# A two-block transformer kernel: experts two rounds ahead, attention banks regrouped, q laid out by its product, the router in halves

## The chip, the cores and the metric

The kernel runs on one core of a Trainium2 chip. The metric is device microseconds (us) from one execution, lower is better. The core has five engines that this text names: TensorE (PE: matrix products and transposes into eight PSUM banks), VectorE (DVE), ScalarE (ACT), GpSimd (POOL) and SyncE (SP, which only issues transfers). Each runs its own instructions strictly in the order written, and the engines meet through semaphores that are written out by hand. Transfers are issued by SP and POOL, each on a queue of its own, and are carried by 16 DMA engines.

## The reference, cut to what matters

Two residual blocks over 1,024 tokens (two batches of 512) of width 256. The change touches the first.

```python
xn = _layernorm(x)
x = x + _L0_attn_ref(xn, ...) + _L0_ffn_ref(xn, ...)     # block 0
xn = _layernorm(x)
x = x + _L1_attn_ref(xn, ...) + _L1_ffn_ref(xn, ...)     # block 1

# _L0_attn_ref: 128 heads, one q and one key a token; only the 32 largest and 32 smallest keys are used
attn_top = softmax(q[..., None] * top_keys[:, :, None, :]); attn_bot = softmax(q[..., None] * bot_keys[:, :, None, :])
out = where(q > 0, attn_top @ top_vals, attn_bot @ bot_vals) @ Wo.T

# _L0_ffn_ref: 64 experts of width 176, 6 a token, at most 128 tokens an expert, plus a shared expert of width 352
gate_vals, idx = top_k(softmax(xf @ gate_w.T), 6)
h = silu(xe @ w1.T) * (xe @ w3.T);  ye = h @ w2.T         # for each expert, over its 128 slots
out = sum of gate * ye over a token's experts  +  shared expert
```

## The kernel before

**Head.** Tokens are normalised and transposed, then multiplied with the router's weights (bank 6), and with the weights of keys, values and q. VectorE finds each token's six experts with max-of-eight steps and builds a key for each (token, expert); TensorE turns these keys so that an expert is a row, ScalarE copies them out of PSUM, and VectorE sorts each row in 16 steps (L1024 to L1027). Two transposes and a few steps (L1032 to L1038) give the token list of every expert, `sidx`. GpSimd splits v into three bf16 parts, scales the router's scores and computes part of the shared expert; TensorE's six pairs of shared products (`shared_up`) all stand ahead of the experts. q is copied in a positive and a negated half into `q32`, stored to memory and loaded again by 64 small transfers from SP's queue (L480), which put heads on the partitions where the attention wants them.

**Expert loop** (e = 0 to 63). GpSimd gathers 128 token rows (L605, into four slots), TensorE transposes them (`tokens_T`, bank 0), ScalarE copies (L798), TensorE multiplies with w1 and w3 (`up`, bank 1), ScalarE takes tanh (L803), VectorE two steps (`hidden`, L1109 and L1112), TensorE transposes (`hidden_T`, L1519), ScalarE copies (L807), TensorE multiplies with w2 (`down`, bank 3), ScalarE scales by the gate (L814), GpSimd adds the rows to a sum in memory (L612), waiting for the add two experts before. Weights come in a ring of four slots; SP issues those of expert e + 4 when down(e) is done. In round e TensorE does tokens_T(e+1), attention steps, hidden_T(e), up(e+1), down(e), so it is one expert ahead.

**Attention in the loop.** From round `START` = 15 a group of four-times-eight heads is done every three rounds (16 groups, i is the round within a group): i = 0 logits in four banks (L1551), exps on ScalarE (L819), i = 2 the weighted sum into bank 6 (L1563), VectorE's copy (L1117), in the next group's i = 0 four transposes back into bank 6 (L1570) and nine VectorE steps that read that bank (`normalise`, L1140 to L1148). The largest and smallest keys with their positions are searched by VectorE in rounds fixed by the table `SEARCH_AT`; the positions go to memory, come back spread over all partitions (L493, 1 MB for each batch and side), become one-hot rows (L1096), and TensorE picks the values with them (`values`, 96 small bf16 products a visit), which ScalarE copies (L793). `VALUES_AT`, `OT_AT` and so on say in which round each step stands. `ternary` steps of block 1's weights fill VectorE in rounds 28 to 43.

## Time and profile before

| | |
|---|---|
| runs | 544.05, 547.74, 551.38 us, median 547.74 |
| the profiled execution | 545.79 us; its span 543.4 |
| busy of the span | PE 84%, DVE 56%, POOL 50%, ACT 44% |
| chain that ended last | PE 54%, DVE 16%, ACT 11%, DMA 5%, POOL 5% |
| moved | 73.76 MB, 136 GB/s over the span |

Busy is an average over stages that differ. What a stage costs is read from the time between two marks, and what ends its waits from the list of waits. In the rows below a line such as L814 is a line of the kernel, `x8` the number of instructions merged in a row, the bracket the idle time ahead of them and what ended it. A matmul in f32 shows as two records.

### The profile page before, as it was taken

To read this page: it belongs to the slowest core of one execution; us is meant where nothing else is said; L and a number is where in the kernel's file an instruction comes from. 1 tells how busy PE (TensorE), PEld (TensorE's weight loads), DVE (VectorE), ACT (ScalarE), POOL (GpSimd) and SP (SyncE) were. 2 spreads that over 40 slices of the span, in tenths; PEclk is the share of its full clock that TensorE was granted. 3 is DMA by queue.
4 is the path that set the end of the run, shared out by engine and by line. 5 is a ranking of instruction groups with operands and counts; after the bars stand their busy time and mean duration, and the time that the engine had idled before them with its cause. 6 is when DMAs were issued, how large, how long until landed. Compare 5 with 4: busy or idle time off the path is not lost.

```text
span 543.4 us, 8149 instructions
## 1 busy us (share of the span) xinstructions
PE 455.3 (84%) x2752; PEld 290.2 (53%) x2752; DVE 306.8 (56%) x840; ACT 238.0 (44%) x652; POOL 273.9 (50%) x252
## 2 busy tenths in 40 slices
PE   3989695877798888888888888886889799899957
PEld 1764253555555556455566555555334666555636
DVE  5379243664444544667653334344669857676674
ACT  2155321431454554655554545550670843433322
POOL 4069523774376654665655555650543033365654
PEclk9999967997899999999999999999799799979898
DMA  8905227989469875588867767847000000000002
GB/s 300 388 14 185 61 63 179 248 222 291 115 166 326 230 181 139 153 208 196 203 170 182 186 181 181 211 74 264 20 1 0 0 2 1 1 1 2 2 1 77
DMA packets 39768, 73.76 MB, mean 136 GB/s; under 512 B 6672, under 2 KB 20848, under 8 KB 39088
## 3 DMA queue, kind: packets, MB, share of 16 engines
q1 hardware_dynamic: 26832, 52.01, 29.5%
q0 software_dynamic: 12896, 21.24, 19.7%
q8 instruction: 22, 0.36, 0.3%
q14 instruction: 18, 0.15, 0.1%
HBM read 58.87 MB, written 14.35 MB: 135 GB/s over the span
## 4 chain that ended last, share of the span: by engine, by line
PE 54%; DVE 16%; ACT 11%; issue 8%; DMA 5%; POOL 5%; DVEq 0%; POOLq 0%; ACTq 0%
PE ps L1395 31%; PE ps L1551 4%; PE ps L1709 3%; PE ps L1728 3%; PE ps L1563 3%; ACT big L819 3%; PE ps L1519 3%; PE ps L1400 2%; DMA routed<-big 2%; POOL big L605 2%; POOL routed L612 2%; DVE big L1264 2%; DVE big L1250 2%; DMA big<-tok_tab,big 2%; DVE big L1109 1%
## 5 line engine op out<-in xcount | busy, mean ns | idle before, releaser
L1395 PE MATMUL ps<-big 128*128 128x32 bf16 (+6 forms) x1168 | 234.6, 353 | 13.7 <-DMA big<-in_w 6.3
L1395 PEld LDWEIGHTS ps<-big 128*128 128x128 f32 (+3 forms) x1168 | 160.0, 166 | 71.3 <-issue 24.2
L605 POOL DMA_INDIRECT big<-tok_tab,big x64 | 64.2, 1003 | 110.8 <-ACT big L814 102.4
L612 POOL DMA_INDIRECT routed<-big x64 | 102.5, 1601 | 26.9 <-issue 19.9
L1109 DVE SCALAR_TENSOR_TENSOR big<-big,ps 128x176 f32<-128x176 f32 x64 | 21.6, 337 | 139.3 <-ACT big L803 139.1
L807 ACT ACTIVATE big<-ps 88x256 f32<-88x256 f32 x64 | 24.3, 380 | 71.2 <-PE ps L1519 71.2
L1395 PE MATMUL ps<-xnT,big 128*128 128x512 f32 (+1 forms) x104 | 49.8, 635 | 1.8 <-ACT xnT L725 0.9
L798 ACT ACTIVATE big<-ps 128x256 f32<-128x256 f32 x64 | 24.6, 384 | 43.3 <-PE ps L1400 42.8
L803 ACT ACTIVATE big<-ps 128x176 f32<-128x176 f32 x64 | 20.5, 320 | 40.6 <-PE ps L1395 40.6
L1519 PE MATMUL ps<-cst,big 128*88 128x128 f32 x128 | 26.9, 293 | 11.0 <-ACT big L798 9.0
L1400 PE MATMUL ps<-cst,big 128*128 128x128 f32 x144 | 28.8, 284 | 7.0 <-DMA big<-tok_tab,big 6.8
L1395 PEld LDWEIGHTS ps<-xnT,big 128*128 128x128 f32 (+1 forms) x104 | 20.4, 202 | 26.8 <-issue 25.1
L819 ACT ACTIVATE big<-ps 128x512 f32<-128x512 f32 x64 | 34.2, 588 | 0.0
L814 ACT ACTIVATE big<-ps,big 128x256 f32<-128x256 f32 x64 | 30.1, 470 | 2.2 <-PE ps L1395 1.8
L1519 PEld LDWEIGHTS ps<-cst,big 128*88 128x88 f32 x128 | 11.8, 128 | 35.4 <-issue 20.4
L1400 PEld LDWEIGHTS ps<-cst,big 128*128 128x128 f32 x144 | 20.7, 147 | 17.6 <-DMA big<-tok_tab,big 5.3
L1709 PE MATMUL ps<-big 32*128 32x512 f32 x128 | 25.0, 665 | 4.9 <-DVE big L1372 4.9
L1395 PE MATMUL ps<-big,xnT 128*128 128x256 f32 (+1 forms) x96 | 24.2, 415 | 5.9 <-ACT xnT L947 5.3
L1563 PE MATMUL ps<-big 128*32 128x512 f32 x128 | 17.0, 601 | 14.1 <-DVE big L1148 14.0
L1551 PE MATMUL ps<-big 32*128 32x512 f32 x128 | 25.1, 637 | 2.8 <-ACT big L793 2.7
L1372 DVE TENSOR_TENSOR big<-ps,big 128x512 f32<-128x512 f32 x32 | 21.2, 676 | 9.7 <-PE ps L1709 9.5
L1400 PE MATMUL ps<-cst,xn 128*128 128x128 f32 x48 | 11.0, 358 | 17.4 <-DVE xn L987 15.1
(188 smaller groups left out, 659.6 us busy)
## 6 DMA issues: line engine op xcount, KB each, us to landing
big<-in_w SPq DMA_DIRECT2D x64, 352.0 KB
big<-in_w SPq DMA_DIRECT2D x64, 160.0 KB
big<-idx_dram SPq DMA_DIRECT2D x4, 1024.0 KB, 8.5
routed<-big POOLq DMA_DIRECT2D x2, 1152.0 KB
big<-routed SPq DMA_DIRECT2D x4, 512.0 KB, 5.9
tok_tab<-xn SPq DMA_DIRECT2D x1, 1280.0 KB, 5.1
big<-in_w_rkvgo SPq DMA_DIRECT2D x1, 1280.0 KB, 8.0
xs<-in_x SPq DMA_DIRECT2D x2, 512.0 KB, 4.1
```

The costliest lines, as they stand in the source:

```text
L605: nc.gpsimd.indirect_dma_start(xe[:, e % SLOTS, :], None, tok_tab, bass.IndirectOffsetOnAxis(ap=sidx[:, e:e + 1], axis=0))\
L612: nc.gpsimd.indirect_dma_start(routed[e % 2], bass.IndirectOffsetOnAxis(ap=sidx[:, e:e + 1], axis=0), ye[:, e % SLOTS, :], None, compute_o ...
L798: nc.scalar.activation(xeT[:, e % 2, :, :], PS[0][:, 0:D].rearrange("p (c n) -> p c n", c=DC), ACT.Copy).then_inc(s_xeT, 1)
L814: nc.scalar.activation(ye[:, e % SLOTS, :], PS[3][:, 0:D], ACT.Copy, scale=xe[:, e % SLOTS, D + e:D + e + 1]).then_inc(s_y, 1)
L819: nc.scalar.activation(ex[:, c, :], l_bank[c][:, :], ACT.Exp).then_inc(s_ex, 1)
L1109: nc.vector.scalar_tensor_tensor(ge[:, u, :], th[:, u, :], 1.0, PS[1][:, 0:INTER], ALU.add, ALU.mult).then_inc(s_ge, 1)
L1395: last = nc.tensor.matmul(o, w, m, start=(n == 0), stop=(n == len(pairs) - 1))
L1400: last = nc.tensor.transpose(bank[:, c * P:(c + 1) * P], src[:, c * P:(c + 1) * P], ident)
L1519: last = nc.tensor.transpose(hT_bank(e)[:, c * P:(c + 1) * P], hm[:, e % 2, c * IC:(c + 1) * IC], ident)
L1551: nc.tensor.matmul(l_bank[c][:, :], sk[rows, b, k // 4, 4 * (k % 4):4 * (k % 4) + 4, :].rearrange("p i n -> p (i n)"), qs[rows, b, k // 4, ...
L1563: last = nc.tensor.matmul(PS[6][32 * c:32 * c + 32, :], vps[:, c, :], ex[:, c, :], start=True, stop=True, skip_group_check=True)
L1709: nc.tensor.matmul(PS[q][:, :], kT[rows, f, tok(t)], rhead[rows, f, :, tok(t)], start=True, stop=True).then_inc(s_a1p, 1)
```

## The change

- **Rounds.** Up products alternate between banks 1 and 7 and stand two experts ahead; tokens are transposed three ahead, after the up product; down goes to bank 2. Gathers have six slots. Weights of up and down have semaphores of their own: up's slot is free after the up product. TensorE, ScalarE and VectorE change their order in a round accordingly.
- **Attention.** Logits take banks 3 to 6, all four started together once the natural-order copy of the group before is done. The weighted sum goes back into bank 3, natural order into bank 4, both in round i = 2, and ScalarE copies the latter out, so that `normalise` reads SBUF.
- **q.** GpSimd copies Wq with its columns in the attention's order (eight small copies); four products then give q in place, and one Relu with a sign per partition makes both halves. The store and the 64 loads are gone.
- **Router and sort.** Router products stand between the transposes, in two halves of four tiles and two banks; the top-8 steps work on raw logits, half by half; the sort reads its first row from PSUM; VectorE makes the reversed copy. Shift and exp are off the way to the sort.
- **One-hot rows** are spread in quarters (eight transfers of 512 KB for four of 1 MB), one a round. Values of batch 1 come in four visits, at rounds 26, 29, 32 and 35.
- **Shared expert.** Two of six pairs move into rounds 2 and 4; all hidden steps are VectorE's, none GpSimd's.

```diff
-SEARCH_AT = ([n // 3 for n in range(SEARCHES)], [9 + n // 3 if n < 18 else 15 + (n - 18) // 2 for n in range(SEARCHES)])
+SEARCH_AT = ([-1] * 6 + [0, 1] + [2 + n // 3 for n in range(14)], [8 + n // 2 for n in range(SEARCHES)])
-VALUES_AT = ((13, 14), (26, 29))
+VALUES_AT = ((12, 12, 14, 14), (26, 29, 32, 35))
+SHARED_UP_AT = (2, 4)
...
-        l_bank = (PS[2], PS[4], PS[5], PS[7])
-        v_bank_of = ((PS[6], PS[7]), (PS[5], PS[7]))
+        up_bank = (PS[1], PS[7])
+        l_bank = (PS[3], PS[4], PS[5], PS[6])
+        val_bank = ((PS[3], PS[4], PS[5], PS[6]), (PS[5], PS[5], PS[5], PS[5]))
...
-            sp.wait_ge(s_q32, B)
-            sp.dma_start(q_dram.rearrange("s h n -> h s n"), q32).then_inc(s_qst, 16)
-            for side in range(2):
-                for k in range(4):
-                    for a in range(Q4):
-                        for b in range(B):
-                            sp.dma_start(qs[first::RG, b, :, :], q_v[side, k, a, :, b, :, :]).then_inc(s_qsl, 16)
...
+            pool.wait_ge(s_wqkg, 32)
+            for c in range(DC):
+                for x in range(2):
+                    for side in range(2):
+                        last = nc.gpsimd.tensor_copy(places[:, side, :, :, :], heads)
...
+            xnT_copies(0, range(6))
+            router_logits(0)
+            xnT_copies(0, range(6, NT))
+            router_exp(0)
+            router_logits(1)
...
+            def natural_copy(a):
+                act.wait_ge(s_natp, a + 1)
+                nc.scalar.activation(avT, l_bank[1][:, :], ACT.Copy).then_inc(s_nat, 1)
...
+                if attends and i == 2:
+                    natural_copy(a)
                 scale_out(e)
+                if attends and i == 2 and a < NG - 1:
+                    place_values(a + 1)
...
             def logits(a):
+                if a:
+                    pe.wait_ge(s_nat, a)
+                if e - 1 in VALUES_AT[1]:
+                    pe.wait_ge(s_ev, 5 + VALUES_AT[1].index(e - 1))
...
             def weighted(a):
-                if a:
-                    pe.wait_ge(s_nrm, NORM * a)
...
                 hidden_T(e)
-                if e + 1 < E:
-                    up(e + 1)
+                if e + 2 < E:
+                    up(e + 2)
+                if e + 3 < E:
+                    tokens_T(e + 3)
+                if attends and i == 2:
+                    to_natural(a)
                 down(e)
```

SP's queue behind the token table. `tok_tab` is the table that gathers read, `in_w` the experts' weights; the semaphores in brackets are those waited for. Before:

```order
L469 DMA tok_tab<-xn 128x8x320 [waits gate_steps]
L472 DMA q_dram<-big 128x2x1024 [waits q_halves_copied]
L480 DMA big<-q_dram 4x2x512 [waits q_stored]
L480 DMA big<-q_dram 4x2x512 x63
L458 DMA big<-in_w 128x704 [waits y_in_psum]
L460 DMA big<-in_w 80x512
```

Of the change, the same place:

```order
L479 DMA tok_tab<-xn 128x8x320 [waits gate_steps]
L463 DMA big<-in_w 128x704 [waits h_in_psum] x3
L469 DMA big<-in_w 80x512 [waits y_in_psum]
```

The store of q and its 64 loads no longer stand between the token table and expert 4's weights, whose up part (128x704) now waits for the up product of expert 0 and not for its down product.

TensorE in a round with logits (round 18, group 1). Before, L1551 is the logits, L1519 hidden_T, L1395 up (352 columns) and down (256), L1400 tokens_T:

```order
L1551 MATMUL ps2<-big 128x512 [waits attn_exp_done]
L1551 MATMUL ps4<-big 128x512 [waits attn_exp_done]
L1551 MATMUL ps5<-big 128x512 [waits attn_exp_done]
L1551 MATMUL ps7<-big 128x512 [waits attn_exp_done]
L1519 MATMUL ps0<-cst,big 88x128 [waits xeT_copied,hidden_done]
L1519 MATMUL ps0<-cst,big 88x128
L1395 MATMUL ps1<-big 128x352 [waits xeT_copied,expert_weights3]
L1395 MATMUL ps1<-big 128x352
L1395 MATMUL ps3<-big 128x256 [waits y_scaled,hT_copied]
L1395 MATMUL ps3<-big 128x256
L1400 MATMUL ps0<-cst,big 128x128 [waits xe_gathered0]
L1400 MATMUL ps0<-cst,big 128x128
```

Of the change, a round with logits (round 21, group 2; round 18 has the same order), where L1624 is the logits, L1594 hidden_T, L1455 up and down, L1460 tokens_T:

```order
L1624 MATMUL ps3<-big 128x512 [waits attn_nat_copied]
L1624 MATMUL ps4<-big 128x512
L1624 MATMUL ps5<-big 128x512
L1624 MATMUL ps6<-big 128x512
L1594 MATMUL ps0<-cst,big 88x128 [waits xeT_copied,hidden_done]
L1594 MATMUL ps0<-cst,big 88x128
L1455 MATMUL ps7<-big 128x352 [waits xeT_copied,up_weights3]
L1455 MATMUL ps7<-big 128x352
L1460 MATMUL ps0<-cst,big 128x128 [waits hT_copied,xeT_copied,xe_gathered0]
L1460 MATMUL ps0<-cst,big 128x128
L1455 MATMUL ps2<-big 128x256 [waits y_scaled,hT_copied,down_weights1]
L1455 MATMUL ps2<-big 128x256
```

The logits have one wait in place of four, tokens_T stands between up and down and belongs to an expert two further on, and the up product is one expert further on, in the other of its two banks.

ScalarE around the first visit of batch 1's values, of the change (end of round 26, start of round 27): L843 copies natural order, L834 scales the expert's output, L852 places values for the next group, L813 copies the picked values, L839 is an exp of the logits, L827 the hidden copy:

```order
L843 ACTIVATE big<-ps4 128x512 [waits attn_nat_in_psum]
L834 ACTIVATE big<-ps2,big 128x256 [waits routed_added0,y_in_psum]
L852 ACTIVATE big<-big 32x2x4x2 [waits values_ready,attn_out_in_psum]
L852 ACTIVATE big<-big 32x2x4x2 x3
L813 ACTIVATE big<-ps5 32x128 [waits values_in_psum,values_ready]
L813 ACTIVATE big<-ps5 32x128 x3
L839 ACTIVATE big<-ps3 128x512 [waits attn_logits_in_psum]
L827 ACTIVATE big<-ps0 88x256 [waits hT_in_psum]
```

Before, the placing stood two rounds later, and the value copies came directly behind the scaling; natural order had no copy on ScalarE.

## Rows read from the trace of the kernel before

**Rows 1.** Timeline of ScalarE: start us, us, engine, line, operation, shapes, count, idle before
```profile
76.85 0.47 ACT L814 ACTIVATE big<-ps,big 128x256 f32<-128x256 f32 x1
...
146.76 0.47 ACT L814 ACTIVATE big<-ps,big 128x256 f32<-128x256 f32 x1
...
365.23 0.48 ACT L814 ACTIVATE big<-ps,big 128x256 f32<-128x256 f32 x1 [1.22 <-PE ps L1395]
```

**Rows 2.** Timeline of TensorE, a round in mid-stage: logits, hidden transpose, token transpose
```profile
245.38 1.14 PE L1551 MATMUL ps<-big 32*128 32x512 f32 x8
246.45 0.42 PE L1519 MATMUL ps<-cst,big 128*88 128x128 f32 x2
...
248.76 0.38 PE L1400 MATMUL ps<-cst,big 128*128 128x128 f32 x2
```

**Rows 3.** Windows: us, busy us (count) of each engine, granted clock, DMA share, GB/s
```profile
66.40:82.80 16.40, 14.54 (x45) 9.09 (x46) 6.66 (x19) 4.53 (x14) 5.58 (x6) 0.69 0.31 78
...
160.00:174.00 14.00, 12.60 (x76) 8.17 (x74) 7.35 (x26) 7.65 (x22) 8.35 (x7) 1.00 0.96 290
237.28:249.46 12.18, 10.48 (x56) 6.56 (x56) 8.48 (x29) 6.90 (x22) 7.78 (x6) 1.00 0.84 207
```

**Rows 4.** Waits of TensorE in 66.4:366: who waited for whom, us in total, times, longest
```profile
PE ps L1563 <- DVE big L1148: 14.0, 15, 1.1
PE ps L1519 <- ACT big L798: 9.0, 16, 0.6
PE ps L1400 <- DMA big<-tok_tab,big: 6.8, 3, 3.7
PE ps L1395 <- DMA big<-in_w: 6.3, 1, 6.3
PE ps L1551 <- ACT big L793: 2.7, 3, 1.9
```

**Rows 5.** Timeline of SP's queue: issues of q, then of expert 4's weights
```profile
47.46 35.27 SPq L480 DMA_DIRECT2D big<-q_dram  x64
82.78 0.44 SPq L458 DMA_DIRECT2D big<-in_w  x1
```

**Rows 6.** Timeline of TensorE: up and down early, late logits, up and down in mid-stage
```profile
71.84 4.26 PE L1395 MATMUL ps<-big 128*128 128x352 f32 x8
...
202.52 2.23 PE L1551 MATMUL ps<-big 32*128 32x512 f32 x4 [0.42 <-ACT big L793]
...
246.71 2.21 PE L1395 MATMUL ps<-big 128*128 128x352 f32 x8
```

**Rows 7.** Timeline of TensorE in the head: router products, four shared pairs
```profile
14.18 7.06 PE L1395 MATMUL ps<-big,xnT 128*128 128x64 f32 x32 [0.56 <-ACT xnT L725]
...
40.89 13.97 PE L1395 MATMUL ps<-xnT,big 128*128 128x512 f32 x32 [0.83 <-ACT big L754]
```

**Rows 8.** Timeline of VectorE in the head: first and last sort step, token lists
```profile
31.57 0.69 DVE L1025 MAX8 big<-big 128x8 f32<-128x512 f32 x1 [3.03 <-ACT big L743]
...
54.33 0.69 DVE L1025 MAX8 big<-big 128x8 f32<-128x512 f32 x1
...
62.01 0.22 DVE L1038 TENSOR_TENSOR big<-nat_tmp 128x64 int32<-128x64 f32 x1
```

**Rows 9.** Groups by line and shape, GpSimd: busy us, mean ns, idle before
```profile
L555 POOL CAST big<-big 128x1024 bf16<-128x1024 f32 x2 | 2.1, 1034 | 19.1 <-ACT big L732 19.1
...
L594 POOL TENSOR_TENSOR big<-big 128x64 f32<-128x64 f32 x4 | 1.1, 293 | 0.2
```

**Rows 10.** Timeline of ScalarE and TensorE: copies of values, placing, a visit of values
```profile
147.11 2.23 ACT L793 ACTIVATE big<-ps 32x128 f32<-32x128 f32 x8
...
155.59 0.89 ACT L826 ACTIVATE big<-big 32x16 f32<-32x16 f32 x4
...
212.44 3.08 PE L1395 MATMUL ps<-big 128*128 128x32 bf16 x96
```

**Rows 11.** Chain of waits in 98:110: start us, us, what
```profile
102.94 6.06 DMA routed<-big
```

More of the change, by code:

```diff
@@ L319, in block_kernel @@
         s_idx = sem("value_index_split")
-        s_idxst = [sem(f"value_index_stored{b}") for b in range(B)]
-        s_bidx = [sem(f"value_index_spread{i}") for i in range(2 * B)]
+        s_idxst = sem("value_index_stored")
+        s_bidx = [sem(f"value_index_spread{side}") for side in range(2)]
         s_vsp = sem("v_split_steps")
@@ L614, in routed_add @@
                   .then_inc(s_sc[e % 2], 16)
-            split_v(0)
+            for half in range(B):
+                shift(half)
             gates()
-            split_v(1)
-            for i in range(POOLED):
-                shared_hidden(i)
+            for b in range(B):
+                split_v(b)
             pool.wait_ge(s_abs, 2)
@@ new lines, in _ @@
+            note(nc.vector.memset(sc[:, :, E:E + 2], -3.0e38))
+            dve.wait_ge(s_x[0], 16)
+            ln_stats(0)
+            dve.wait_ge(s_x[1], 16)
+            for t in tiles_of(1):
+                note(nc.vector.bn_stats(stats[:, t, :], xs[:, t, :]))
+            dve.wait_ge(s_rstd, 1)
+            ln_tile(0, 0)
+            ln_tile(0, 1)
+            settle()
+            ln_aggregate(1)
+            ln_tile(0, 2)
+            ln_tile(0, 3)
+            dve.wait_ge(s_rstd, 2)
@@ L1019, in _ @@
+            for half in range(B):
+                top_experts(half)
+            dve.wait_ge(s_lge, B)
+            link(nc.vector.tensor_reduce(rsm[:, 0, :], se, AX, ALU.add))
             nc.vector.reciprocal(rsm[:, 1, :], rsm[:, 0, :]).then_inc(s_rsum, 1)
-            dve.wait_ge(s_skT, 1)
+            dve.wait_ge(s_skTp, 1)
             for r in range(CAP // 8):
                 c = slice(8 * r, 8 * r + 8)
-                link(nc.vector.max(slots[:, c], slotk))
+                row = slotk if r else PS[4][:, :]
+                link(nc.vector.max(slots[:, c], row))
@@ L1026, in _ @@
                 if r < CAP // 8 - 1:
-                    link(nc.vector.match_replace(slotk, slots[:, c], slotk, 0.0))
-            nc.vector.tensor_scalar(slots[:, 0:1], slots[:, 0:1], 0.0, None, ALU.add).then_inc(s_slots, 1)
+                    link(nc.vector.match_replace(slotk, slots[:, c], row, 0.0))
+            nc.vector.tensor_copy(slotr, slots[:, ::-1]).then_inc(s_slots, 1)
             dve.wait_ge(s_slotsTp, 1)
@@ L1175, in _ @@
             dve.wait_ge(s_tsum, 1)
+            shared_hidden(0)
+            for n in range(SEARCHES):
+                if SEARCH_AT[0][n] < 0:
+                    search(0, n)
             hidden(0)
@@ L1465, in _ @@
             pe.wait_ge(s_wsh, 16)
-            for i in range(4):
-                if i < 3:
-                    pe.wait_ge(*((s_qm, 2), (s_keys, B), (s_q32, B))[i])
-                shared_up(i)
+            shared_up(0)
+            shared_up(1)
+            pe.wait_ge(s_slots, 1)
+            for k, ranks in enumerate((slots, slotr)):
+                last = nc.tensor.transpose(PS[6][:, k * P:(k + 1) * P], ranks, ident)
+            last.then_inc(s_slotsTp, 1)
             pe.wait_ge(s_abs, 2)
@@ L1569, in to_natural @@
                 for t in range(TPB):
-                    last = nc.tensor.transpose(PS[6][:, tok(t)], avT[:, tok(t)], ident)
+                    last = nc.tensor.transpose(l_bank[1][:, tok(t)], avT[:, tok(t)], ident)
                 last.then_inc(s_natp, 1)
@@ L1613, in _ @@
                         keys_apart(b)
-                    for side in range(2):
-                        if e == VALUES_AT[b][side]:
-                            values(b, 2 * side)
-                            values(b, 2 * side + 1)
+                    for n in range(4):
+                        if e == VALUES_AT[b][n]:
+                            values(b, n)
                 hidden_T(e)
-                if e + 1 < E:
-                    up(e + 1)
+                if e + 2 < E:
+                    up(e + 2)
+                if e + 3 < E:
+                    tokens_T(e + 3)
+                if attends and i == 2:
+                    to_natural(a)
                 down(e)
```

452 lines of the change are left out of this document (241 added, 211 removed).

## The prediction

> **What bounds the kernel now.** I read the expert loop's marks first: ScalarE scales the output of expert 0 at 76.85 us, of expert 14 at 146.76 and of expert 63 at 365.23 [rows 1]. The profiled execution took 545.79 us, its span 543.4, so 2.4 lie outside. The program falls into a head (to 76.85), 14 rounds that carry few attention steps (69.9 us, 5.0 each), 49 rounds with all of them (218.5 us, 4.46 each), and 178.2 us of block 1 behind, which the change leaves alone.
>
> A round costs TensorE 2.69 us when nothing is waited for: hidden transpose at 246.45, up and down, tokens transposed until 248.76 + 0.38 [rows 2]. A group of three rounds with its attention steps (logits, weighted sum, return to natural order) takes 12.18 in mid-stage, as in the window 237.28:249.46, and TensorE is busy for 10.48 of it [rows 3]. The list of its waits names the rest: 14.0 us in 15 waits of the weighted sum for VectorE's last normalising step, which holds the same bank, and 9.0 us in 16 waits of the hidden transpose for ScalarE's token copy [rows 4]. Without them a group is 12.18 - 0.93 - 0.56 = 10.7. So this stage is TensorE's own work plus two short waits in each group, one from a shared bank, one from too little lead.
>
> The first 14 rounds are slow for other reasons. SyncE's queue shows 64 issues of q, 35.27 us long, and the first weights of expert 4 issued only behind them, at 82.78 [rows 5]; TensorE waits 6.3 us for those. Gathers cost 6.8 us in 3 waits [rows 4]. The granted clock was 0.69 in 66.4:82.8 [rows 3], a mixture of 1.2 and 2.4 GHz, and the same eight up and down pieces that take 2.21 us elsewhere took 4.26 [rows 6].
>
> **The change, part by part.**
>
> *Head.* The router's products now stand between the transposes; the block that ended at 21.24 [rows 7] ends at 20 to 21; I take 20.5. Before, 10.3 us passed to the first round of the sort at 31.57 [rows 8]: shift and exp, top-8 of both halves, keys and v ahead in TensorE's queue, and ScalarE's copy out of PSUM. Now the second half needs a copy (0.4), its top-8 steps (2.4, an estimate: half of the steps of both halves), four transposes (0.6) and hand-overs (0.3): the sort starts at 24.2. Its 16 rounds took 31.57 to 55.02 [rows 8], so it ends at 47.7. ScalarE's exp of half 0 now stands ahead of its copy of half 1 and waits for GpSimd, which first places the q weights by 8 copies of 64 elements a row. These are not in the trace: 0 from below, 1.0 each from a copy of 1,024 elements above; the nearest row, 64 elements, is 0.29 [rows 9]. At 0.29 they take 2.4 us, and GpSimd is free before the first half arrives; at 1.0 the sort starts some 3 us later.
>
> While the sort runs, TensorE has one v product, the keys (as large as one shared pair, 13.97 / 4 = 3.5), q twice that (7.0), four v products (3.6, estimated at half the columns of q), 16 transposes (2.2) and two shared pairs (7.0) [rows 7]: with 0.9 for the v product 24.2 us, and a wait of 0.9 for ScalarE's copies, so that the sorted slots are transposed at 49.3, not at 47.7. Indices follow 0.6 + 1.5 us later, at 51.5 against 62.23 [rows 8]. Two shared pairs (7.0) and ScalarE's three reads of the last (1.65) come ahead of the first tokens, at 58.8; the gather has landed by then. Until expert 0 is scaled TensorE then has two token transposes, each with a copy (1.4), two up products with a third token transpose between (2.8), hidden, up, tokens and down (2.7) and hand-overs (0.4): 7.3 us at full clock, so 66.1: **10.7 us saved** (7 if TensorE starts cold or GpSimd is late).
>
> *Rounds 1 to 14.* 64 q loads are gone from SyncE's queue, so weights of expert 4 are issued when round 0 frees their slot, and gathers run six ahead. TensorE then has 14 x 2.69 = 37.7, the two shared pairs moved in here 7.2, ScalarE's reads of them ahead of the next hidden copy 2 x 1.0, the keys product 1.1, values in two visits 2 x 3.08 [rows 10], 1.5 where eight value copies (2.23) delay a hidden copy, and 2 for one-hot rows that arrive late (0 to 5): 57.7 us, **12.2 saved**. At other limits: an expert moves its weights, tokens and sums in 0.84 x 12.18 / 3 = 3.4 us of all DMA engines [rows 3]; 14 of them and 2 MB of one-hot rows at 290 GB/s (7) make 55, a share of 0.95, and 0.96 is seen in 160:174.
>
> The one-hot rows now come as eight transfers of 512 KB, not four of 1,024. They lie beside weight traffic: in 160:174, where two of the large ones fall, TensorE waits for no transfer. I price this edit at nothing; without that cover each more transfer adds its own latency. The Trainium skill, DMA: Bandwidth & Descriptors, Bandwidth, says to batch towards 1 MiB, since a fixed cost of about 2 us falls on each DMA; by its fit four more would add 8 us, an estimate, if they stood one after the other on the path, and the sum would be 517.
>
> *Rounds 15 to 63.* The weighted sum goes to logits bank 0, which ScalarE has read long before, natural order to bank 1, and ScalarE copies it out, so no step of VectorE's normalising holds a bank: the 14.0 us go. Tokens are copied a round earlier, with the down product as cover: the 9.0 go, and the 2.7 on value copies [rows 4]. Logits were split where two of four banks came late: four together take 1.14 [rows 2], but there the first pair takes as long by itself and the second 2.23 [rows 6], so 2.2 us were lost beyond the wait, in two groups 4.4; all four now start together. Removed: 14.0 + 9.0 + 2.7 + 4.4 = 30.1.
>
> Added: the values of batch 1 come in four visits (26, 29, 32, 35), all in one bank that the next round's logits need, and ScalarE copies them behind the scaling (0.47), and behind the placing (0.89) that is now there too [rows 1, 10]. With 1.1 for four copies, the logits behind each visit wait 2.45 us: 9.8 in all. Before expert 15 the eight copies hold them for 2.6. Placing for group 0 waits for GpSimd's picking: 1.2. ScalarE's new copy (0.59) fills it to some 8.5 of 10.7 us; I leave 0.15 in each of 16 groups. Together 16.0. So 218.5 - 30.1 + 16.0 = 204.4, **14.1 saved**. If a late ScalarE cost 0.7 a group it would be 6.
>
> *Sum.* 545.8 - 10.7 - 12.2 - 14.1 = 508.8, **509 us**. The runs' median is 547.74, 2 us above the profiled one; I stay with the profiled sum.
>
> **The rivals.**
>
> *New waits cheaper:* if copies of the values end ahead of the logits, 9.8 come back: 499. For it: VectorE and GpSimd have room. Against: ScalarE's order is fixed, and its rows leave no slack there.
>
> *Cold or late start:* TensorE stands some 2 us before the first tokens and has gaps in round 0. Three slow rounds cost 2 us each in up and down alone, late one-hot rows 3 more: 518. The rows show the clock low after such a start [rows 3, 6]; but the gaps were longer there. The Trainium skill, TensorE: Matmul & The Clock Gate, Part 1, has the clock throttled by default and released by activity; the row at 71.84 agrees. By that rule a head that ends with TensorE standing would land here.
>
> *DMA engines become the bound:* if their share cannot pass the 0.84 of the steady groups, rounds 1 to 14 take 55 / 0.84 = 65 and the groups stay at 12.18, while 13.6 of new waits (9.8, 2.6, 1.2) stand against 7.1 of old ones removed (2.7, 4.4): 545.8 - 10.7 - 4.5 + 6.5 = 537. Against: 0.96 at 290 GB/s, without a wait, in 160:174 [rows 3].
>
> *No gain or slower:* each sum into memory waits for the one two experts before. The chain shows 6.06 us from issue to landing in a dense stretch [rows 11], a pace of 3.03 a round. If denser traffic makes it 9.2, rounds take 4.6 us, as now on average, and nothing but the head is left; from 9.6 up the kernel is slower than 546. Nothing in the trace shows a sum that late.
>
> *The lead brings nothing:* that would need TensorE waits of another kind; the list of waits excludes it for the mid-stage.
>
> **How the numbers follow.** Forecast (501 to 514) 0.50; cheaper waits (487 to 501) 0.18; cold or late start (514 to 526) 0.20; DMA-bound (526 to 541) 0.10; the sums' pace (over 541) 0.02. The range 493 to 526 leaves out nearly half of the cheap end and the last two, together 0.2. Around a median of 547.7, 2% (about what a measurement of this kernel can tell from no change) lies at 537, in the middle of the DMA case: faster 0.93, within 2% 0.05, slower 0.02.
>
> **What would show it.** Expert 0 scaled near 66 us, expert 14 near 124, expert 63 near 328; SyncE issuing expert 4's weights right after round 0's up product; lean groups at 10.7 to 11.0; waits of the weighted sum for VectorE gone; four waits of logits for value copies near 2.4 us each; DMA share over 0.9. Wrong if lean groups stay at 12, if gathers or weights head the list of waits, or if the granted clock stays low past round 3.

## The result, and the profile after

The changed kernel took **504.23 us** (median of 504.84, 505.60, 503.61 and 497.14), the kernel before 548.62 beside it on the same chip: a ratio of 0.913, 95% interval 0.898 to 0.928, faster. Ratios here and below leave out executions more than 1.5% above the fastest of the same kernel (504.84 and 505.60 of the changed one), so they are not always the quotients of the medians. Forecast were 509 and 493 to 526. The profiled execution took 504.84 us, its span 503.1.

The marks come first. Timeline of ScalarE of the changed kernel, the scaling of experts 0, 14 and 63 [rows 1]:

```profile
62.15 0.47 ACT L834 ACTIVATE big<-ps,big 128x256 f32<-128x256 f32 x1 [0.48 <-PE ps L1455]
...
124.73 0.47 ACT L834 ACTIVATE big<-ps,big 128x256 f32<-128x256 f32 x1 [0.48 <-PE ps L1455]
...
325.39 0.47 ACT L834 ACTIVATE big<-ps,big 128x256 f32<-128x256 f32 x1 [1.24 <-PE ps L1455]
```

| us | before | forecast | after | after, second run |
|---|---|---|---|---|
| head, to the scaling of expert 0 | 76.85 | 66.1 | 62.15 | 63.01 |
| rounds 1 to 14 | 69.91 | 57.7 | 62.58 | 60.59 |
| rounds 15 to 63 | 218.47 | 204.4 | 200.66 | 200.59 |
| block 1 behind | 178.2 | 178.2 | 177.7 | 174.6 |

The last column is the first run of the study, profiled at 500.54 us. The forecast sum is 4 us above the profiled execution and 4.8 above the median. That it came so near is in part luck: three of its terms missed by 3 to 5 us each, and the misses partly cancel: the head by -4.0 and -3.1, rounds 1 to 14 by +4.9 and +2.9, rounds 15 to 63 by -3.7 and -3.8 (after, and in the last column). The part behind, which the change leaves alone, differs by 3 us between two executions.

Waits of TensorE in the expert loop of the changed kernel (who waits for whom, us in total, times, longest) [rows 4]:

```profile
PE ps L1624 <- ACT big L813: 13.1, 5, 2.8
PE ps L1460 <- ACT big L827: 3.7, 3, 1.8
PE ps L1455 <- DVE big L1151: 3.7, 1, 3.7
PE ps L1460 <- DMA big<-tok_tab,big: 2.9, 1, 2.9
```

The 14.0 us of the weighted sum for VectorE are gone, and so are the 9.0 of the hidden transpose for the token copy. In their place the logits wait 13.1 us for ScalarE's copies of the values. Two waits of 3.7 and 2.9 are for the one-hot compare (L1151) and for gathered tokens.

Windows of the changed kernel: us, busy us (count) of PE, PEld, DVE, ACT, POOL, then granted clock, DMA share, GB/s [rows 3]:

```profile
56.00:62.40 6.40, 5.78 (x27) 4.13 (x28) 3.00 (x7) 2.83 (x9) 0.95 (x1) 1.00 0.59 162
62.40:92.00 29.60, 27.66 (x120) 17.79 (x119) 20.46 (x56) 13.71 (x38) 19.38 (x15) 1.00 0.85 210
92.00:104.00 12.00, 8.76 (x37) 5.29 (x35) 4.53 (x15) 4.55 (x13) 7.84 (x7) 0.93 0.95 272
104.00:125.00 21.00, 15.52 (x228) 12.28 (x228) 10.42 (x24) 6.43 (x21) 10.70 (x7) 0.71 0.84 214
228.60:238.90 10.30, 10.30 (x60) 6.34 (x64) 8.44 (x28) 7.57 (x22) 7.89 (x7) 1.00 0.92 231
```

From 62 to 92 us TensorE is busy for 93% of the time at full clock. From 92 to 104 the DMA engines are at 0.95 and TensorE falls to 73%; in the stretch behind the granted clock is 0.71, a mixture of its two levels of 1.2 and 2.4 GHz. In mid-stage (last row) TensorE has no gap left: a group without extras takes 10.2 us from mark to mark.

### The profile page after: what moved, and what is told of

The parts are those of the page before. It is cut to its first block, busy times and chain, and to the rows that moved or that the text cites. A ratio compares the mean times of both kernels' runs of the same rounds, so it can differ in the third digit from the quotient of the medians.

```text
span 503.1 us, 8257 instructions
## 1 busy us (share of the span) xinstructions
PE 438.6 (87%) x2768; PEld 282.1 (56%) x2768; DVE 313.2 (62%) x846; ACT 249.6 (50%) x671; POOL 269.7 (54%) x253
## 4 chain that ended last, share of the span: by engine, by line
PE 66%; DVE 13%; ACT 7%; DMA 5%; issue 4%; POOL 4%; DVEq 0%; POOLq 0%; ACTq 0%
PE ps L1455 41%; PE ps L1460 4%; PE ps L1782 4%; PE ps L1801 3%; PE ps L1624 3%; DMA routed<-big 3%; PE ps L1632 3%; PE ps L1594 3%; DVE big L1082 2%; DVE big L1080 2%; DVE big L1324 2%; DVE big L1310 2%; POOL routed L624 2%; PE ps L1639 1%; DVE big L1432 1%
## 5 line engine op out<-in xcount | busy, mean ns | idle before, releaser
L1455 PE MATMUL ps<-big 128*128 128x32 bf16 (+6 forms) x1168 | 239.9, 348 | 5.5 <-DVE big L1151 3.7
L1455 PEld LDWEIGHTS ps<-big 128*128 128x128 f32 (+3 forms) x1168 | 153.5, 166 | 47.1 <-issue 19.7
L624 POOL DMA_INDIRECT routed<-big x64 | 104.9, 1640 | 35.3 <-issue 15.5
L1455 PE MATMUL ps<-xnT,big 128*128 128x512 f32 (+1 forms) x112 | 50.9, 608 | 0.9 <-ACT xnT L737 0.9
L827 ACT ACTIVATE big<-ps 88x256 f32<-88x256 f32 x64 | 23.9, 374 | 47.0 <-PE ps L1594 47.0
L839 ACT ACTIVATE big<-ps 128x512 f32<-128x512 f32 x64 | 37.9, 592 | 7.6 <-PE ps L1624 7.3
L834 ACT ACTIVATE big<-ps,big 128x256 f32<-128x256 f32 x64 | 30.4, 475 | 21.6 <-PE ps L1455 17.7
L1460 PEld LDWEIGHTS ps<-cst,big 128*128 128x128 f32 x144 | 19.8, 143 | 30.5 <-issue 18.0
L1460 PE MATMUL ps<-cst,big 128*128 128x128 f32 x144 | 28.3, 280 | 9.0 <-ACT big L827 3.7
L1455 PEld LDWEIGHTS ps<-xnT,big 128*128 128x128 f32 (+1 forms) x112 | 21.0, 191 | 26.4 <-issue 24.6
L1455 PE MATMUL ps<-big,xnT 128*128 128x256 f32 (+1 forms) x96 | 26.6, 431 | 5.4 <-ACT xnT L984 5.3
L1624 PE MATMUL ps<-big 32*128 32x512 f32 x128 | 19.2, 669 | 13.1 <-ACT big L813 13.1
L1782 PE MATMUL ps<-big 32*128 32x512 f32 x128 | 24.9, 665 | 4.7 <-DVE big L1432 4.7
L1594 PE MATMUL ps<-cst,big 128*88 128x128 f32 x128 | 26.3, 288 | 1.2 <-ACT big L818 1.2
L1594 PEld LDWEIGHTS ps<-cst,big 128*88 128x88 f32 x128 | 13.5, 126 | 24.1 <-issue 18.1
L1460 PE MATMUL ps<-cst,xn 128*128 128x128 f32 x48 | 11.8, 362 | 17.0 <-DVE xn L1028 8.2
L1455 PEld LDWEIGHTS ps<-big,xnT 128*128 128x128 f32 x96 | 21.4, 264 | 8.4 <-ACT xnT L984 5.5
```

What stands on the lines that cost most here:

```text
L624: nc.gpsimd.indirect_dma_start(routed[e % 2], bass.IndirectOffsetOnAxis(ap=sidx[:, e:e + 1], axis=0), ye[:, e % SLOTS, :], None, compute_o ...
L827: nc.scalar.activation(heT[:, e % 2, :, :], hT_ps.rearrange("p (c n) -> p c n", c=2), ACT.Copy)\
L834: nc.scalar.activation(ye[:, e % SLOTS, :], PS[2][:, 0:D], ACT.Copy, scale=xe[:, e % XSLOTS, D + e:D + e + 1]).then_inc(s_y, 1)
L839: nc.scalar.activation(ex[:, c, :], l_bank[c][:, :], ACT.Exp).then_inc(s_ex, 1)
L1455: last = nc.tensor.matmul(o, w, m, start=(n == 0), stop=(n == len(pairs) - 1))
L1460: last = nc.tensor.transpose(bank[:, c * P:(c + 1) * P], src[:, c * P:(c + 1) * P], ident)
```

## The experiments

Each run stood beside the kernel before on its chip, so ratios compare. The stretches are from the profiled execution of each.

| run | us | ratio to before, 95% | head | rounds 1 to 14 | 15 to 63 |
|---|---|---|---|---|---|
| changed kernel again | 501.73 | 0.928 (0.922 to 0.934) | 63.0 | 60.6 | 200.6 |
| values copied first | 490.10 | 0.904 (0.899 to 0.909) | 62.8 | 61.2 | 189.3 |
| q still on the queue | 509.61 | 0.944 (0.937 to 0.951) | 62.1 | 69.9 | 197.7 |
| up one ahead | 548.97 | 1.016 (1.009 to 1.022) | 63.0 | 64.3 | 243.2 |
| up one ahead, copy first | 520.35 | 0.968 (0.962 to 0.975) | 62.3 | 63.4 | 216.8 |
| normalise from PSUM | 521.70 | 0.974 (0.964 to 0.984) | 62.6 | 62.1 | 219.3 |
| one-hot rows in halves | 498.13 | 0.928 (0.921 to 0.935) | 63.2 | 57.2 | 198.1 |
| quarters, two a round | 502.08 | 0.933 (0.925 to 0.941) | 62.5 | 57.8 | 203.1 |
| light weight loads | 497.78 | 0.915 (0.910 to 0.920) | 62.5 | 56.5 | 200.7 |
| all shared pairs in the head | 507.91 | 0.932 (0.923 to 0.942) | 73.7 | 56.7 | 200.6 |
| values first, halves | 492.58 | 0.906 (0.899 to 0.912) | 62.7 | 57.6 | 190.4 |
| the same, one-hot a round later | 492.04 | 0.905 (0.896 to 0.914) | 62.7 | 57.9 | 193.9 |

**Changed kernel again.** No edit.

> The changed kernel once more, beside the others of this call. All theories: 497 to 506 us, expert 14 scaled near 125 us, expert 63 near 325 us.

501.73 us, with the same list of waits: 13.1 for value copies, 2.9 for the one-hot compare, 3.7 for tokens.

**Values copied first.** ScalarE copies the values ahead of the natural-order copy, the scaling and the placing of its round:

```diff
                 if attends and i == 0:
                     exps(a, 2)
+                for b in range(B):
+                    for n in range(4):
+                        if e == VALUES_AT[b][n]:
+                            values_out(b, n)
                 if attends and i == 2:
                     natural_copy(a)
                 scale_out(e)
```

> ScalarE copies the picked values ahead of the natural-order copy, the scaling and the placing, not behind them. Theory (the 13.1 us of logits waits are ScalarE's order, and each makes TensorE's clock fall behind it): four waits of 2.6 us go, and the slow pieces behind them, so rounds 15 to 63 take 187 to 190 us instead of 200.7, and the kernel 487 to 494. Rival (the copies only push the scaling back, and with it gathers and sums, which then make TensorE wait): rounds 15 to 63 take 197 or more, the kernel 500 to 505.

Rounds 15 to 63 took 189.3 us, 11.3 less, and the kernel 490.1. Waits of TensorE in this run:

```profile
PE ps L1455 <- DVE big L1151: 5.2, 1, 5.2
PE ps L1624 <- ACT big L843: 3.1, 4, 0.8
...
PE ps L1624 <- ACT big L813: 1.8, 1, 1.8
```

The waits for value copies (L813) fall from 13.1 to 1.8. What is late next is ScalarE's natural-order copy (L843), which now stands behind them, at 0.8 a visit. So the four visits were held by ScalarE's order, as the prediction put it. The four rounds behind the visits take 16.0 us instead of 30.0, the four with the visits 24.3 instead of 22.0. Of the 11.3 us, 4.5 are two slow rounds of the changed kernel that don't occur here (the last section has them).

**q still on the queue.** The store of q and 64 loads stand on SP's queue again, into words that nothing reads; q itself is placed by its product as in the changed kernel.

```diff
+            sp.dma_start(q_dram, qs.rearrange("p b x n -> p (b x n)")).then_inc(s_out, 16)
+            sp.wait_ge(s_out, 16)
+            for first in range(RG):
+                for b in range(B):
+                    sp.dma_start(spare[first::RG, b * S:(b + 1) * S], q_dram[first::RG, b * 2 * S:b * 2 * S + S]).then_inc(s_out, 16)
```

> As the changed kernel, but SP again stores q to memory and issues 64 loads of it (into words that nothing reads) behind the token table. Theory (SP's queue held up the weights of the fifth expert): these are issued near 77 us instead of 58, TensorE waits 10 to 14 us for them in round 2 and runs slow after it, and the kernel takes 512 to 520. Rival (the ring of four slots hides the loads, and the first rounds gained from the longer lead): no wait over 2 us for weights, 498 to 506.

Rounds 1 to 14 take 69.9 us instead of 60.6. SP's queue (timeline) and TensorE's first wait for weights in this run [rows 4, 5]:

```profile
39.91 32.15 SPq L487 DMA_DIRECT2D big<-q_dram  x61
72.11 1.39 SPq L464 DMA_DIRECT2D big<-in_w  x3
```

```profile
PE ps L1465 <- DMA big<-in_w: 7.2, 1, 7.2
```

The weights of expert 4, issued at 58.25 without the q loads, are issued at 72.11 here (77 expected), and TensorE waits 7.2 us for them (10 to 14 expected). The kernel loses 7.9 us, less than the 10 to 18 that 512 to 520 stood for; of the 9.3 us lost in rounds 1 to 14 the profile gives 2.9 back in rounds 15 to 63, where one slow round behind a value visit occurs and not two.

**Up one expert ahead.** Tokens two ahead and up one, as the distances were before; banks and copies stay as changed.

```diff
-                if e + 2 < E:
-                    tanh(e + 2)
+                if e + 1 < E:
+                    tanh(e + 1)
-                if e + 3 < E:
-                    tokens_in(e + 3)
+                if e + 2 < E:
+                    tokens_in(e + 2)
```

(TensorE's order, the first weights and the waits accordingly.)

> As the changed kernel with its two up banks, six gather slots and attention banks, but up one expert ahead and tokens two ahead. Theory (the second round of lead covers tanh, VectorE's two steps and ScalarE's queue): TensorE waits 0.2 to 0.7 us in each round for the hidden rows, lean groups take 11 to 12 us instead of 10.23, the kernel 514 to 530. Rival (the regrouped banks did it all): lean groups stay at 10.3, the kernel 498 to 507.

548.97 us, far above the 514 to 530 expected, and 1.6% slower than the kernel before. Waits of TensorE:

```profile
PE ps L1637 <- DVE big L1172: 25.2, 16, 1.8
PE ps L1622 <- ACT big L813: 13.1, 5, 2.8
```

The return to natural order, now in the same round as the weighted sum, waits 16 times for VectorE's copy of that sum (L1172). In VectorE's order the copy stands behind `hidden(e + 1)`, whose up product comes late when it is only one expert ahead. That is an order, not the lead itself, so it was taken apart:

**Up one ahead, VectorE's copy first.**

```diff
-                if e + 1 < E:
-                    hidden(e + 1)
                 if 0 <= a < NG and i == 2:
                     out_copy(a)
+                if e + 1 < E:
+                    hidden(e + 1)
```

> Up product one expert ahead, tokens two, as in the run with one ahead, but VectorE's copy of the weighted sum stands ahead of the hidden product in its order. Theory (of the 48 us lost there, the 23.5 us of waits of the return to natural order were VectorE's order; the lead itself is worth about 0.3 us a round, from ScalarE's exps ahead of its tanh): stretch from expert 14 to 63 210 to 222, kernel 512 to 525, those 15 waits gone or under 5 us in all. Rival (the shorter lead itself costs it all): stretch stays at 235 to 243, kernel 540 to 550.

Rounds 15 to 63 come down from 243.2 to 216.8 us; the same wait is 3.0:

```profile
PE ps L1637 <- DVE big L1172: 3.0, 4, 0.9
```

What is left against the changed kernel is 16 us in these 49 rounds. Plain rounds take 2.7 to 2.8 instead of 2.5, which is some 5 us of it; most of the rest stands in rounds 20 to 41. The weights of a product are loaded ahead of it (PEld, the weight loads of TensorE), and those of the hidden transpose now wait for VectorE's second hidden step, in 126:342 of this run:

```profile
PEld ps L1592 <- DVE big L1165: 10.2, 19, 0.8
```

In the changed kernel's second run the same wait is 2.5 us in 3. With a lead of one, tanh and two steps of VectorE stand between an up product and the hidden transpose of the next round, with little but the down product to cover them. Of the 42.6 us that a lead of one cost in the first form, 26.4 were VectorE's order and 16.2 the lead with what follows from it. ScalarE's exps ahead of tanh, which the expectation named, were not tested by themselves. The stage gained 17.8 us by the whole change, so the shorter lead alone gives nearly all of it back.

**Normalise from PSUM.** The copy of the natural-order result is taken out; VectorE's nine steps read bank 4, and the next logits wait for the ninth.

```diff
-                    dve.wait_ge(s_nat, a + 1)
+                    dve.wait_ge(s_natp, a + 1)
-                nat = avT.rearrange("p (t c m) -> p t c m", t=TPB, c=4)
+                nat = l_bank[1][:, :].rearrange("p (t c m) -> p t c m", t=TPB, c=4)
-                    pe.wait_ge(s_nat, a)
+                    pe.wait_ge(s_nrm, NORM * a)
```

(The nine steps also stand together in the round of the logits; the changed kernel has five there and four a round later.)

> ScalarE's copy of the natural-order result is taken out; VectorE normalises out of the PSUM bank itself, in nine steps in a row, and the logits of the next group wait for the ninth. Theory (the copy is what frees the bank in time): 15 groups wait 1.5 to 2.5 us each for VectorE, the stretch from expert 14 to 63 grows from 200.6 to 223 to 238, kernel 524 to 540, the wait named is that of the first logits piece for VectorE. Rival (the bank was not the point; VectorE has room and finishes in the shadow of hidden, up and down): stretch within 5 us of 200.6, kernel 497 to 507.

```profile
PE ps L1619 <- DVE big L1202: 15.5, 10, 1.9
```

The row is of 55:330; to the stage's end at 344 it is 17.0 us in 11. Rounds 15 to 63 grow by 18.7 us to 219.3, which is where they were before the change (218.5). The expected place, a little under the expected size: in most groups the round of the logits takes 5.3 us instead of 3.7. A copy of 0.59 us on an engine with room, with the split of the steps that it allows, buys about 1.2 us a group. This edit and the shorter lead each give about the whole 17.8 us back, so the parts of the change need one another, and what each is worth can't be added up.

**One-hot rows in halves, and quarters two a round.** The first issues 1 MB in each of the two rounds behind the index store, the second two times 512 KB in the same rounds; the changed kernel 512 KB in each of four rounds.

```diff
-                    if 0 < e - INDEX_AT[b] <= 4:
-                        spread_index(b, e - INDEX_AT[b] - 1)
+                    if 0 < e - INDEX_AT[b] <= 2:
+                        spread_index(b, 2 * (e - INDEX_AT[b] - 1))
+                        spread_index(b, 2 * (e - INDEX_AT[b] - 1) + 1)
```

> The one-hot rows of each batch come as two transfers of 1 MB in the two rounds behind the index store, not as four of 512 KB in four rounds. Theory (the DMA engines are full in rounds 8 to 12, so the amount decides and not the size): the stretch from expert 0 to expert 14 within 1.5 us of the changed kernel's 60.6, kernel 498 to 505; the one-hot wait of TensorE (3.7 us) stays or is up to 2 us different. Rival (each transfer of 512 KB costs about 2 us of its own, the estimate by the skill's page): the rows are complete 4 us or more earlier, the wait goes, the stretch falls to 57 and the kernel to 494 to 498. Other rival (large transfers hold up gathers and weights): the stretch grows by 2 us or more, with new waits for tokens or weights.

> Four transfers of 512 KB as in the changed kernel, but two in each of the two rounds behind the index store: against the halves only the size of a transfer differs, against the changed kernel only the rounds. Theory (amount decides): stretch from expert 0 to 14 within 1 us of the halves'. Rival (fixed price of a transfer): 2 to 4 us longer than the halves'. If it is the spreading over rounds that matters, both differ from the changed kernel's 60.6 in the same direction.

In rounds 1 to 14 halves take 57.2 us and quarters in the same rounds 57.8; quarters in four rounds took 60.6 and 62.6, and 62.1 on the chip of these two runs (normalise from PSUM, which leaves these rounds alone). Window of the run with halves:

```profile
92.00:104.00 12.00, 9.04 (x42) 5.87 (x40) 6.87 (x18) 5.37 (x15) 8.75 (x7) 1.00 1.04 309
```

The size of a transfer makes 0.7 us there, no more than two executions of one kernel differ by. Which rounds they stand in makes 3 to 5 us: the first compare needs the rows of one side, which are issued in one round here and in two in the changed kernel, and the engines carry 309 GB/s against 272. In the changed kernel weights (L463, L469) go between the two quarters (L497) on SP's queue, here its timeline:

```profile
94.74 0.34 SPq L497 DMA_DIRECT2D big<-idx_dram  x1
95.13 0.44 SPq L463 DMA_DIRECT2D big<-in_w  x1
95.62 0.80 SPq L469 DMA_DIRECT2D big<-in_w  x2
96.46 0.34 SPq L497 DMA_DIRECT2D big<-idx_dram  x1
```

The second quarter, issued at 96.46, lands 9.6 us later; the whole megabyte of the run with halves, issued at 96.01, lands after 6.6. VectorE's first compare with halves, then with two quarters a round (106.06 in the changed kernel, shown below):

```profile
102.67 1.29 DVE L1151 TENSOR_SCALAR big<-big,cst 128x4096 bf16<-128x4096 bf16 x1 [4.31 <-DMA big<-idx_dram]
```

```profile
102.90 1.29 DVE L1152 TENSOR_SCALAR big<-big,cst 128x4096 bf16<-128x4096 bf16 x1 [5.56 <-DMA big<-idx_dram]
```

But the kernel's time doesn't show a gain: the ratios are 0.928 and 0.933 against 0.928. The 5 us between halves and quarters in rounds 15 to 63 are a gather 2.1 us late in round 26, a fall of the clock in the round after it (2.1 longer) and 1.1 more in round 15; whether the quarters have a part in that wasn't tried. The Trainium skill, DMA: Bandwidth & Descriptors, has a fixed cost of about 2.0 us for each DMA (Anatomy of one DMA, for transfers issued by GpSimd) and the rule to batch to 1 MiB or more (Bandwidth). Here four of 512 KB and two of 1 MB differ by less than one such cost, with other transfers under way beside them.

**Light weight loads.** Of the weights of experts 12 to 17 only a quarter of the columns is loaded, with the same transfers and waits (so these experts compute with old columns):

```diff
+                light = (slice(None), slice(0, 1), slice(0, 176)) if 12 <= e <= 17 else (slice(None),) * 3
+                sp.dma_start(w13r[e % SLOTS][light], w_13[e][light]).then_inc(s_wu[e % SLOTS], 16)
```

> The changed kernel, but of the weights of experts 12 to 17 only a quarter of the columns is loaded (132 KB an expert instead of 528, in as many transfers and with the same waits; these experts compute with old columns). That takes 2.4 MB off SyncE's queue in rounds 6 to 13, a little more than the 2 MB that the one-hot rows of batch 0 put there. Theory (the DMA engines are full in rounds 8 to 12, and late one-hot rows and tokens follow from that): TensorE's waits for the one-hot compare (2.9 to 3.7) and for gathered tokens (2.9 to 3.7) there fall under 1 us together, the stretch from expert 0 to 14 falls from 60.6 to 62.6 to 54 to 57.5, the kernel by 4 to 8 us to 494 to 498. Rival (these waits come from the gathers' own queue and from the latency of the one-hot transfers, whatever else is on the engines): both waits stay at 2 us or more, the stretch at 59 to 62. Other rival (VectorE's compare stands behind the slow returns of attention, not behind its rows): the tokens come in time, the one-hot wait stays.

```profile
PE ps L1457 <- DVE big L1153: 2.0, 1, 2.0
...
PE ps L1462 <- DMA big<-tok_tab,big: 0.9, 1, 0.9
```

Rounds 1 to 14 fall to 56.5 us. The kernel's ratio of 0.915 (0.910 to 0.920) lies under that of the changed kernel's second run (0.922 to 0.934) and inside that of its first (0.898 to 0.928), so the time by itself does not settle a gain. The two waits fall from 6.6 to 2.9, not under 1 as expected. So with 2.4 MB less on the engines the transfers come less late and most of the loss is gone. But the halves bring the stretch to 57.2 with all of the bytes, at a share of 1.04: it is when the rows and tokens arrive that costs, not the full engines by themselves. About 2 us of one-hot wait remain here, and their cause was not tried further.

**All shared pairs in the head.** `SHARED_UP_AT = ()`, all six pairs and their copies ahead of the first tokens.

> All six shared pairs stand in the head, none in rounds 2 and 4. Theory (head and rounds are both TensorE's own work there, so a pair only changes its place): expert 0 is scaled 7 to 8 us later than the changed kernel's 62 to 63, the stretch from expert 0 to 14 is 5 to 9 us shorter than its 60.6, the kernel within -2 to +4 us of 502. Rival (the first rounds are held by the DMA engines, as the 55 us of transfers would have it): the stretch falls by no more than 3 us, since round 2 and 4 then wait for weights or tokens, and the kernel takes 506 to 510. Other rival (weights and one-hot rows loaded during the longer head relieve rounds 8 to 12): the stretch falls by more than 9 and the kernel to 494 to 499.

Expert 0 is scaled 10.7 us later (7 to 8 expected), rounds 1 to 14 are 3.9 us shorter than the 60.6 (5 to 9 expected). TensorE's waits for gathered tokens grow to 8.8 in 6:

```profile
PE ps L1461 <- DMA big<-tok_tab,big: 8.8, 6, 4.1
```

Seven us of work less in these rounds bring four: with less work TensorE comes up against the transfers. The stretch lies near both limits, so neither theory holds alone. The head loses 3 to 4 us more than the two pairs: 1.65 for a second wait on ScalarE's reads, and a fall of the clock. Window of this run [rows 3]:

```profile
62.40:74.00 11.60, 9.32 (x34) 5.47 (x33) 2.98 (x8) 4.56 (x12) 0.00 (x0) 0.85 0.24 66
```

The granted clock is 0.85 there, against 1.00 in the changed kernel before its expert 0; the first two up products take 2.30 and 1.92 us and not 1.35. With the pairs left in the head, expert 0 is scaled at 73.7, only 3.2 ahead of the kernel before: most of the head's gain needs the pairs moved out. In the profile two pairs in the rounds are the better place, with expert 14 scaled at 123.6 against 130.4; the kernel takes 507.9 against 501.7, though the intervals of the ratios overlap.

**Combinations.**

> Both edits that helped together: ScalarE copies the values out ahead of its other evictions of the round, and the one-hot rows come as halves in two rounds. Theory (separate places, so the gains add): stretch from expert 0 to 14 56 to 59, from expert 14 to 63 185 to 189, kernel 484 to 489. Rival (what the halves saved at rounds 11 and 12 is the noise of one-hot arrival, as the run with values first had 61.2 there): kernel 489 to 494, no different from values first alone.

> As the one before, and the first half of the one-hot compare for batch 0 one round later (12 and 13), with the first two value visits at 13. Theory (the one-hot rows are late at round 12 since the DMA engines are full; a round more covers it): the wait for the one-hot compare (1.6 to 5 us) goes, the stretch from expert 0 to 14 falls to 54 to 57, the kernel 1 to 4 us under the run before. Rival (four value visits in two successive rounds put the copies and the logits of group 0 behind one another): the wait comes back in front of round 15, kernel within 1.5 us of the run before or above.

492.6 and 492.0 us: no different from values first alone (ratios 0.906 and 0.905 against 0.904), where 484 to 489 was expected. The gain of the halves in rounds 1 to 14 shows in the profile again (57.6 against 61.2), but not in the time. A round later the wait for the one-hot compare is gone, but tokens are waited for instead (4.5 us in 4), and the stretch stays at 57.9. The version to keep is values first: 490.1 us, 9.6% under the kernel before.

## Why the prediction was right, and where it was not

*Head, -10.7 forecast, -14.7 and -13.8 measured.* Its steps, in the changed kernel: the copies of Wq on GpSimd, ScalarE's copy of the second half's logits, the first and the last maximum of the sort, TensorE's last product under the sort, the slots transposed, the token lists, two shared pairs, first tokens [rows 7 to 9]:

```profile
10.03 2.32 POOL L559 COPY big<-big 128x64 f32<-128x64 f32 x8
```

```profile
18.46 0.39 ACT L748 ACTIVATE big<-ps 128x256 f32<-128x256 f32 x1 [0.91 <-PE ps L1455]
```

```profile
22.59 0.70 DVE L1080 MAX8 big<-ps 128x8 f32<-128x512 f32 x1 [0.37 <-PE ps L1503]
...
45.36 0.69 DVE L1080 MAX8 big<-big 128x8 f32<-128x512 f32 x1
...
48.13 0.23 DVE L1093 TENSOR_TENSOR big<-nat_tmp 128x64 int32<-128x64 f32 x1
```

```profile
38.76 7.03 PE L1455 MATMUL ps<-xnT,big 128*128 128x512 f32 x16
46.37 0.44 PE L1540 MATMUL ps<-cst,big 128*128 128x128 f32 x2 [0.58 <-DVE big L1083]
...
46.78 7.11 PE L1455 MATMUL ps<-xnT,big 128*128 128x512 f32 x16
55.56 0.44 PE L1460 MATMUL ps<-cst,big 128*128 128x128 f32 x2 [1.67 <-ACT big L795]
```

GpSimd's copies were 0.29 each, as the row of 64 elements had it (2.32 against 2.4). The sort started 1.6 us earlier than forecast: the last router product was done by 18.46, 2 us before the 20.5 that was taken for it. The step that failed is the next: "the sorted slots are transposed at 49.3, not at 47.7", because TensorE's work was to be last. TensorE was done at 45.8 and waited 0.58 for the sort, so the slots were turned at 46.37, 2.9 earlier. Its work under the sort began at 22.39 and not at 24.2, took 23.4 and not 24.2, and the wait of 0.9 for ScalarE's copies isn't there: the two shared pairs start straight behind the transposes of q, at 38.76. Behind it, shared pairs (7.11) and ScalarE's reads (1.67) are as forecast, and the first round took 6.6 us, not 7.3.

*The cold start* did not come: the clock was 1.00 in 56.00:62.40 although TensorE had just stood for 1.67 us. The Trainium skill, TensorE: Matmul & The Clock Gate, Part 1, has the clock throttled by default and released by activity; that pause did not throttle it here. With all pairs in the head it did come, in small: after waits of 1.65, 1.66 and 0.62 us the clock fell (the 0.85 above). The other half of that rival, late one-hot rows, came in both runs of the changed kernel.

*Rounds 1 to 14, 57.7 forecast, 62.6 and 60.6 measured.* That q's loads held the weights was right, and the run with q on the queue shows it by itself. SP issues the up weights of expert 4 as soon as its slot is free:

```profile
58.25 3.13 SPq L463 DMA_DIRECT2D big<-in_w  x3
```

The term that was mis-sized is "2 for one-hot rows that arrive late (0 to 5)". Timeline of VectorE and of TensorE in rounds 11 and 12 of the changed kernel:

```profile
106.06 1.29 DVE L1151 TENSOR_SCALAR big<-big,cst 128x4096 bf16<-128x4096 bf16 x1 [8.84 <-DMA big<-idx_dram]
```

```profile
101.81 0.44 PE L1460 MATMUL ps<-cst,big 128*128 128x128 f32 x2 [2.94 <-DMA big<-tok_tab,big]
...
107.40 3.08 PE L1455 MATMUL ps<-big 128*128 128x32 bf16 x96 [3.66 <-DVE big L1151]
```

One-hot rows cost 3.7, inside that range; a gather, put at nothing since gathers run six ahead, cost 2.9; and part of the products behind them run at the lower clock level (the window's 0.71). The loss is larger than 62.6 - 57.7, since another term was too large: a round was set at 2.69, and rounds without extras take 2.49, 2.8 less in 14. The sum set TensorE's 57.7 beside 55 us of transfers and took the larger, and that holds only if each transfer arrives in time: with 2.4 MB less the stretch takes 56.5, with the same bytes in other rounds 57.2. That the quarters were priced at nothing held for their size; their place, one a round, cost 3 to 5 us in the profiles of this stretch, though no kernel time shows it.

*Rounds 15 to 63, 204.4 forecast, 200.7 measured.* The waits that were to go went, and the new ones came as priced: value copies 13.1 against 9.8 + 2.6 = 12.4. The mis-sized term is the lean group, "10.7 to 11.0" and 0.15 more for ScalarE's new copy, where 10.2 was measured. It was made as 12.18 less the two waits; but TensorE was idle for 12.18 - 10.48 = 1.70 in that group [rows 3], 0.2 more than the waits listed, and all of it went. The new copy cost nothing that shows: ScalarE, put at 8.5 us a group, comes to 6.90 + 0.59 = 7.5 by rows 3, and 7.57 was measured. The rest, some 0.25, lies in the busy time of 10.48 itself, probably because it counts the last piece ahead of each wait to its end. The 2.69 of a round has that fault: a transpose takes 0.38 in the trace, but the next piece starts 0.22 after its start, and plain rounds take 2.46 to 2.49. Against 10.85 a group, 10.2 makes some 10 us in 16 groups. Of these 4.5 were given back: behind two of the value visits the clock fell (below), which no term had. (The aside that a late ScalarE at 0.7 a group would leave 6 us comes to 5.3.)

*The rivals.* New waits cheaper: no, in the changed kernel, though the run with values first shows what it is worth. Bound by the DMA engines: not in the groups (0.92 of the DMA engines with TensorE busy throughout); in rounds 11 and 12 TensorE waited 6.6 us for transfers or what hung on them. The sums' pace: landing took 3.8 at least, 5.0 in the median and 9.7 at most, so the 9.2 of that rival was met, but not on average, and rounds of 2.5 ran beside it.

## What to carry to other kernels

When a bank is reused, list who reads it last and what stands ahead of that reader in its own engine's order: moving one copy to the front of ScalarE's round was worth 11.6 us, where the whole change was worth 39 on that chip. Where TensorE's work and the transfers of a stretch come out within a few per cent of each other, ask for each transfer when it is needed and what stands ahead of it on its queue; here rows issued in two rounds arrived earlier than the same rows spread over four. A longer lead and a new order of copies belong together: with the new order alone and the old lead the kernel was slower than before.

## What the runs showed that was not expected

The same wait can be followed by a slower TensorE or not. Timeline of TensorE in round 27, behind the first visit of batch 1's values, first of the changed kernel, then of the same kernel in its second run:

```profile
174.75 2.09 PE L1624 MATMUL ps<-big 32*128 32x512 f32 x8 [2.58 <-ACT big L813]
176.76 0.65 PE L1594 MATMUL ps<-cst,big 128*88 128x128 f32 x2
177.21 2.55 PE L1455 MATMUL ps<-big 128*128 128x352 f32 x4
```

```profile
173.59 1.14 PE L1624 MATMUL ps<-big 32*128 32x512 f32 x8 [2.57 <-ACT big L813]
174.66 0.42 PE L1594 MATMUL ps<-cst,big 128*88 128x128 f32 x2
174.92 1.35 PE L1455 MATMUL ps<-big 128*128 128x352 f32 x4
```

After a pause of 2.58 us the up product of one expert took 2.55, after 2.57 us it took 1.35. The granted clock of round 27 was 0.63 in the first and 1.00 in the second. The slow case makes such a round 9.3 or 8.0 us instead of 6.4. With up two ahead it met one or two of the four visits in every run that had these pauses, and not always the same ones. In the three runs with values first and pauses of at most 0.8 all of those rounds took 4.0, with the round ahead 0.6 longer, and the clock did not fall there. So the slow rounds come with the long pauses; what decides which of the pauses stays open.
